# Moving the input product of a state-space scan from GpSimd to VectorE

**Profiler page.** The page is one execution under the profiler, slowest core; times in us unless marked ns, Lnnn a source line. Parts: engine busy times, 40 slices in busy tenths (PEclk is TensorE's granted clock), DMA queues, the critical chain, the costliest instruction groups (busy, mean ns, idle before and its releaser), DMA issues. The chain is left out here.

```text
span 4243.1 us, 92272 instructions
## 1 busy us (share of the span) xinstructions
PE 2675.7 (63%) x36266; PEld 1909.2 (45%) x36266; DVE 2362.1 (56%) x4353; ACT 1302.1 (31%) x2944; POOL 1071.3 (25%) x1934
## 2 busy tenths in 40 slices
PE   1374738898664999994189257778263155528785
PEld 1164426666432888883088132222251022217674
DVE  2444667787454555555422236665325899955553
ACT  2232313444341222221044135556123011114342
POOL 4020202222100444441222302222120265500310
PEclk9676769999887999997599678888586577757777
DMA  1240254554002000000098000001140122101100
GB/s 33 45 123 2 90 154 123 121 139 113 23 15 77 0 0 0 0 0 3 25 303 288 27 14 16 18 17 19 66 157 6 61 93 85 79 9 38 42 4 17
DMA packets 272049, 259.28 MB, mean 61 GB/s; under 512 B 127726, under 2 KB 231094, under 8 KB 267430
## 3 DMA queue, kind: packets, MB, share of 16 engines
q1 hardware_dynamic: 263398, 238.84, 19.4%
q0 software_dynamic: 8416, 17.25, 1.2%
HBM read 198.34 MB, written 57.68 MB: 60 GB/s over the span
## 5 line engine op out<-in xcount | busy, mean ns | idle before, releaser
L3248 PE MATMUL p_ms_py<-s_ms_state,ident_sb 128*128 128x512 f32 x256 | 186.5, 896 | 269.7 <-DVE s_ms_state L3229 269.7
L1939 PE MATMUL p_ls_pz<-s_ls_parts,s_ls_U 128*128 128x48 bf16 x7680 | 295.9, 184 | 3.6 <-DVE s_ls_parts L2090 3.6
L3185 POOL TENSOR_TENSOR s_ms_fed<-l3a_dtu,s_ms_bn 128x2048 f32<-128x2048 f32 x32 | 206.6, 6459 | 309.2 <-DMA s_ms_cn<-bc_scratch 177.8
L3226 DVE TENSOR_TENSOR_SCAN s_ms_state<-s_ms_decay,s_ms_fed 128x2048 f32<-128x2048 f32 x32 | 270.3, 8447 | 8.5 <-POOL s_ms_fed L3185 7.4
L2658 ACT ACTIVATE s_l2a_e<-p_l2a_pa 128x1024 f32<-128x1024 f32 x256 | 247.8, 1020 | 80.2 <-PE p_l2a_pa L2595 76.0
L1939 PEld LDWEIGHTS p_ls_pz<-s_ls_parts,s_ls_U 128*128 128x128 bf16 x7680 | 246.0, 96 | 10.2 <-DVE s_ls_parts L2090 4.4
L3248 PEld LDWEIGHTS p_ms_py<-s_ms_state,ident_sb 128*128 128x128 f32 x256 | 71.9, 295 | 385.0 <-DVE s_ms_state L3229 297.8
L2609 PE MATMUL p_l2a_pn<-s_l2a_e,s_l2a_columns 128*32 128x512 f32 x1024 | 159.3, 699 | 81.6 <-DVE s_l2a_sums L2740 80.3
L2062 DVE TENSOR_REDUCE s_ls_sums<-p_ls_pz 128x128 f32<-128x384 f32 (+1 forms) x256 | 116.8, 456 | 136.7 <-PE p_ls_pz L1939 136.3
L2680 POOL TENSOR_TENSOR s_l2a_spread<-s_l2a_query,s_l2a_hot 128x2048 f32<-128x2048 f32 x32 | 115.5, 3630 | 298.2 <-DVE s_l2a_query L2703 298.2
L2595 PE MATMUL p_l2a_pa<-s_l2a_spread,s_l2a_keys 32*128 32x512 f32 x1024 | 183.9, 715 | 3.9 <-ACT s_l2a_e L2658 2.9
(11 more groups left out here) (816 smaller groups left out, 6694.5 us busy)
## 6 DMA issues: line engine op xcount, KB each, us to landing
s_e_weights<-L1f_experts SPq DMA_DIRECT2D x96, 514.0 KB, 5.1
s_e_weights<-L2f_experts SPq DMA_DIRECT2D x23, 768.0 KB, 4.4
s_ms_bn<-bc_scratch SPq DMA_DIRECT2D x16, 1024.0 KB, 4.4
s_ms_cn<-bc_scratch SPq DMA_DIRECT2D x16, 1024.0 KB, 6.5
rel_scratch<-s_pos_padded SPq DMA_DIRECT2D x16, 516.0 KB, 4.9
s_l0a_pos<-rel_scratch SPq DMA_DIRECT2D x16, 512.0 KB, 5.0
qk_scratch<-s_dp_qk SPq DMA_DIRECT2D x16, 512.0 KB, 2.9
s_dm_near<-qk_scratch SPq DMA_DIRECT2D x16, 512.0 KB, 4.7
```

Source lines behind the costliest of these rows:

```text
L1939: mm = pe.matmul(pz[l][q][:, c * 3 * B:(c + 1) * 3 * B], w(c), x, start=False, stop=(i == len(terms) - 1), skip_group_check=True)
L3185: pool.tensor_tensor(fed[c][:], dtu[:, c, :], bn[p][:], ALU.mult).then_inc(fed_ready[c], 1)
L3226: dve.tensor_tensor_scan(state[c][:], decay[c][:], fed[c][:], 0.0, ALU.mult, ALU.add)\
L3248: mm = pe.matmul(py[c][:, part], core.ident[:], state[c][:, part], start=first, stop=True, skip_group_check=True)
```

**Old kernel.**

- median of three runs: 4259.9 us
- the profiled execution's own time: 4244.89 us
- its span: 4243.1 us
- VectorE busy: 2362.1 us (56%)
- GpSimd busy: 1071.3 us (25%)
- ScalarE busy: 1302.1 us (31%)
- TensorE matmuls busy: 2675.7 us (63%)
- the scans (L3226), 32: 270.3 us
- the products on GpSimd (L3185), 32: 206.6 us

**Computes.**

```python
def _selective_scan(u, dt, A, Bm, C, D):
    h0 = jnp.zeros((u.shape[0], u.shape[2], A.shape[1]), u.dtype)

    def step(h, inp):
        dt_t, B_t, u_t, C_t = inp
        dA = jnp.exp(dt_t[..., None] * A)
        h = dA * h + (dt_t * u_t)[..., None] * B_t[:, None, :]
        y = jnp.einsum('bdn,bn->bd', h, C_t)
        return (h, y)
    ...
    return jnp.swapaxes(ys, 0, 1) + u * D
```

**Patch.** GpSimd's program in the scan stage is taken out. The same product, with the same operands, is issued by VectorE at the head of each half step, before its wait for the decay. VectorE also takes over the wait for the B and C rows. The buffers and the other engines' programs stay.

```diff
-            @block.gpsimd
-            def _(pool):
-                def turn(n, p, first):
-                    turns = n // 2 if isinstance(n, int) else (n - p) // 2
-                    pool.wait_ge(bc_in[p], 32 * turns + 32)
-                    for c in range(CI):
-
-                        if not first:
-                            pool.wait_ge(scanned[c], n)
-                        pool.tensor_tensor(fed[c][:], dtu[:, c, :], bn[p][:], ALU.mult).then_inc(fed_ready[c], 1)
-
-                over_states(pool, turn)
...
                 def turn(n, p, first):
+                    turns = n // 2 if isinstance(n, int) else (n - p) // 2
+                    dve.wait_ge(bc_in[p], 32 * turns + 32)
                     for c in range(CI):
                         link = Link(dve, dve_step[c], n)
+                        dve.tensor_tensor(fed[c][:], dtu[:, c, :], bn[p][:], ALU.mult).then_inc(fed_ready[c], 1)
                         dve.wait_ge(decay_ready[c], n + 1)
```

**Outcome.** Faster: a run takes 1.4% less time than it did.

The changed kernel takes 4197.75 us (median of four runs, 4194.35 to 4214.71) against 4260.9 us before (median of four runs, 4253.88 to 4264.28): 63.2 us less. The means of the four runs of each, 4201.1 and 4260.0, stand in a ratio of 0.9862, with a 95% interval of 0.9832 to 0.9891. The prediction was 4201 us.

A forecast was written before the change was run, and what follows sets the result against it. It took VectorE to bound the scan stage, with GpSimd's product already on its path. The loop was to go from 351.5 us to 32 x 9.15 = 292.8, saving 58.7: 4259.9 - 58.7 = 4201 us, between 4191 and 4212.

The forecast's parts named there:

- VectorE is the limit, and the product is on its path already: Scan stage: VectorE has 85.45 us of work in 86; GpSimd's product holds its path for 4.15 us of each period.
- The engines take turns: Scan stage: a scan hardly advances while GpSimd's product runs, so it lasts 8.57 us where it needs about half.
- The product on VectorE takes 2.29: Product moved to VectorE: given 2.29 us, as its shape and types are those of the multiply by C.
- The half step of 9.15: One state, one of two channel chunks, after the change: 2.29 + 4.42 + 2.29 + 0.15, or 9.15 us.
- the 0.15 for a memset and gaps: Last term of the forecast half step: 0.15 us beside product, scan and multiply by C.
- a loop of 292.8 us: Scan loop after the change: 32 x 9.15 = 292.8 us, against 351.5 before, saving 58.7.
- Nothing else reaches the period: Scan loop: ScalarE works 2.1 us and TensorE 5.8 in a period; B and C rows have 18.3 to land.
- TensorE's granted clock: No stage behind the scan stage changes, but this clock may move the time by a few us.
- The other side: Something other than GpSimd's product makes scans 8.57 long; VectorE takes on 73 us, 4333 us; chance of slower 0.03.

**Why the prediction held, with one term a little too large.**

The prediction was 4201 us, between 4191 and 4212; the kernel took 4197.75.

**The cause.** The kernel before ran a product of 128x2048 on GpSimd beside VectorE's scan, and the scan took 8.57 us where it needs 4.42. The two engines did not work side by side: one stood still while the other ran. With the product on VectorE the scans take 4.42 and the product 2.28, and a half step falls from 10.97 to 9.04 us. Where neither engine makes the product, a half step takes 6.82. So the same product had cost VectorE's chain 4.15 us when GpSimd made it and costs 2.22 now; 32 times the difference is 61.8 us, and the kernel became 63.2 us faster.

**VectorE is the limit, and the product is on its path already.** Right. The prediction read this from the ends of the rows: in the kernel before, the scan ended 4.27 us behind the end of GpSimd's product, however early it had started, and the one scan with no product beside it took 4.42. The 4.15 us a period that it gave to the product is also what the kernel with no product measures (10.97 - 6.82). Putting the product back on GpSimd as a spare, with no compute engine waiting for its result, cost 134.5 us (4332.27, one run, against 4197.75), and 4.31 us in nearly every half step: the loss comes from running it there and from no dependence.

**The engines take turns.** Right, and by whole instructions. In that spare-product kernel VectorE's own product, which came second, took 6.59 us instead of 2.29, and from the second half step on the scan was spared. With GpSimd's product cut in four, the scan fell to 5.41, the multiply rose to 3.17, and the time stayed (ratio 1.0011, 0.9995 to 1.0027).

Writing alone does not exclude. In a kernel with GpSimd's product left out but for 16 columns, and tiles filled by GpSimd instead, four fills ran inside one scan, which kept its 4.42, and the kernel took 4127.97 us. That it is the reading of the product that excludes, and not its arithmetic, no run here shows. The Trainium skill (SBUF — State Buffer, section "Who interferes with whom") says that a VectorE instruction with two SBUF inputs contends with a GpSimd instruction that reads SBUF and not with one that only writes it. The traces agree for the scan and for the multiply. The same page of the Trainium skill (section "SBUF: two separate sides") says that whoever starts first has the pair of ports for the whole instruction; a product of 16 columns on GpSimd, started 0.36 us behind a scan, agrees with 4.08 us instead of 0.22.

**The product on VectorE takes 2.29.** Right: 2.28 to 2.29.

**The half step of 9.15.** This term was a little off: the half step is 9.04, because the 0.15 for a memset and gaps was too much. The durations 2.28 + 4.42 + 2.29 make 8.99, and only 0.05 comes on top. An instruction that needs nothing of the one ahead starts before that one's row ends: the multiply starts at 3372.43 with 2.29, and the next product starts at 3374.64, 2.21 later. The 0.11 a half step is 3.5 us over the loop: a loop of 292.8 us was forecast, and 289.5 was measured. In the whole time that is less than the scatter, as the four runs lie between 4194.35 and 4214.71; that the median came within 3.3 us of the 4201 is in part luck. The Trainium skill (Perfetto Trace Analysis, section "Optimizing Scalar/DVE Operations") gives VectorE on SBUF about 60 ns of overhead an instruction, and says that the profiled duration holds about twice that, since the end overlaps with the next instruction; the 0.08 us of overlap here is near its 60 ns.

**Nothing else reaches the period.** Right in the loop: TensorE has 49.31 us of work in 86, ScalarE 20.49. The prediction left a few us for TensorE's granted clock, which was 0.72 over the loop before and 0.76 over the loop after; no scan waited for TensorE in either. Only at the end of the stage, in the trace after, does VectorE wait 1.83 us for TensorE's last sums. Its own work ahead of that wait is as long as before (2.71 and 2.29 us), but the last eight matmuls took 6.70 us at a mean granted clock of 0.56, where in the trace before they took 3.70 at 1.00, the full 2.4 GHz. The wait is not tied to the place of the product: with the product on GpSimd in four pieces it was 1.64 us. What set the clock there was not tried. From the last VectorE instruction ahead of the scan stage to the first layer norm of the last stage the two traces differ by 61.0 us (415.7 against 354.7), of 62.0 in the loop.

**The other side.** The strongest way to a slower kernel was that the scan is 8.57 long for another reason, and that VectorE takes on 73 us for nothing, 4333 us in all. It did not come: the scans are 4.42 from the first on.

**Where a single pair of profiles misleads.** The spans of the two profiled executions differ by 45.5 us only, 15.5 less than the stage. Stages that the change does not touch make up the rest: the scan stage began 6.1 us later in the trace after, and the last stage took 482.7 us from its first layer norm to its last addition against 473.0 before. In the four kernels of the experiments, which leave that stage as it is, the same stretch took 476.5 to 479.2. I count the 9.7 as scatter between executions; what sets it was not tried.

**What to carry to other kernels.**

A VectorE scan, multiply or product that reads two tiles from SBUF and a GpSimd product that reads SBUF did not run side by side in the scan stage of any run here. Count them as one queue: if VectorE is the limit, GpSimd's product costs nearly its full GpSimd time, 4.15 us of 4.49 here, for what VectorE makes in 2.29. To see it, look for instructions of one shape with two durations (4.42 and 8.57 here), and compare the end of the long ones with the end of what the other engine ran. A busy share of 25% for GpSimd over the program, or of 99% for VectorE in the loop (85.45 us of 86), tells nothing of this, since both count standing still as work.

**What the runs showed of the hardware.**

- GpSimd's product of 128x2048 in fp32 took 4.49 us alone and 6.54 behind a multiply on VectorE; cut in four, a piece took 1.26 alone, so 5.04 in all.
- An instruction of GpSimd with almost no work can be long: 16 columns took 4.08 us behind a scan and 2.25 to 2.32 behind a multiply.
- Fills on GpSimd (0.95 us for 128x1024) cost a running scan nothing, and a running multiply nothing.
- VectorE's 2.29 us instructions follow each other at 2.21 us when the second does not need the first.
- VectorE instructions on less than two tiles can be held too, and not all are. In another stage of the kernel before, two products on GpSimd ran from 2528.53 to 2535.75. A reduce of one tile that started beside the second kept its 0.29 us. A TENSOR_SCALAR, which reads one tile and one value for each partition, took 3.19 us, where the median of its 16 is 0.29, and ended at 2535.83:

```profile
2528.53 7.22 POOL L2680 TENSOR_TENSOR s_l2a_spread<-s_l2a_query,s_l2a_hot 128x2048 f32<-128x2048 f32 x2 [4.58 <-DVE s_l2a_query L2703]
...
2532.32 0.29 DVE L2712 TENSOR_REDUCE s_l2a_fmax<-s_l2a_f 128x1 f32<-128x128 f32 x1
2532.64 3.19 DVE L2713 TENSOR_SCALAR s_l2a_f<-s_l2a_f,s_l2a_fmax 128x128 f32<-128x128 f32 x1
```
